# Sums of answers in the last pass shared by GpSimd and VectorE, and two stage heads re-ordered

**Profiler page.** The page is one execution under the profiler, slowest core; times in us unless marked ns, Lnnn a source line. Parts: engine busy times, 40 slices in busy tenths (PEclk is TensorE's granted clock), DMA queues, the critical chain, the costliest instruction groups (busy, mean ns, idle before and its releaser), DMA issues. The chain is left out here.

```text
span 3262.3 us, 62953 instructions
## 1 busy us (share of the span) xinstructions
PE 2761.6 (85%) x17098; PEld 1963.6 (60%) x17099; DVE 1987.7 (61%) x3658; ACT 1300.7 (40%) x2735; POOL 1072.1 (33%) x1447
## 2 busy tenths in 40 slices
PE   5998999999898958877888888869999999809992
PEld 4666666666666637765666666644555555408992
DVE  3656656565666647864555555557777777536664
ACT  2554555545455522212222121214555555524442
POOL 4334243433434221115555555520111111122225
PEclk8999999999999978999999999988999999959996
DMA  2111111111111121121111101022222222053225
GB/s 63 35 30 41 41 27 38 30 38 30 41 33 28 34 76 33 39 84 56 33 32 32 32 21 30 24 62 75 68 66 64 64 64 65 27 158 95 74 71 198
DMA packets 146409, 175.43 MB, mean 54 GB/s; under 512 B 21130, under 2 KB 109730, under 8 KB 145570
## 3 DMA queue, kind: packets, MB, share of 16 engines
q1 hardware_dynamic: 135076, 149.89, 16.0%
q0 software_dynamic: 6912, 18.96, 1.5%
q10 hardware_dynamic: 4224, 4.19, 0.4%
HBM read 90.83 MB, written 37.06 MB: 39 GB/s over the span
## 5 line engine op out<-in xcount | busy, mean ns | idle before, releaser
L560 ACT ACTIVATE soft_probs<-soft_ps_s,soft_mx 128x512 f32<-128x512 f32 x512 | 347.9, 685 | 394.9 <-DVE soft_mx L479 370.6
L479 DVE TENSOR_REDUCE soft_mx<-soft_ps_s 128x1 f32<-128x512 f32 x512 | 329.3, 685 | 236.8 <-PE soft_ps_s L389 224.2
L1807 DVE TENSOR_REDUCE mla_mx<-mla_ps_s 128x1 f32<-128x512 f32 x512 | 334.7, 685 | 135.8 <-PE mla_ps_s L1660 135.7
L1918 ACT ACTIVATE mla_pt<-mla_ps_t 128x512 f32<-128x512 f32 x512 | 289.9, 596 | 269.1 <-PE mla_ps_t L1672 266.9
L389 PE MATMUL soft_ps_s<-soft_ks,soft_qs 128*128 128x512 f32 x1024 | 309.0, 421 | 14.7 <-ACT soft_probs L560 14.7
L398 PE MATMUL soft_ps_p<-ident,soft_probs 128*128 128x128 f32 x2048 | 266.4, 273 | 11.7 <-DVE soft_mx L479 8.5
L398 PEld LDWEIGHTS soft_ps_p<-ident,soft_probs 128*128 128x128 f32 x2048 | 236.5, 140 | 46.4 <-DVE soft_mx L479 10.7
L389 PEld LDWEIGHTS soft_ps_s<-soft_ks,soft_qs 128*128 128x128 f32 x1024 | 170.6, 189 | 148.5 <-issue 58.8
L489 DVE COPY soft_pt<-soft_ps_p 128x512 f32<-128x512 f32 x256 | 175.5, 686 | 137.4 <-PE soft_ps_p L398 132.3
L407 PE MATMUL soft_ps_a<-soft_pt,soft_v 128*64 128x512 f32 x1024 | 251.5, 613 | 0.0
L1660 PE MATMUL mla_ps_s<-mla_stack,mla_pad 128*128 128x512 f32 x512 | 240.4, 477 | 9.2 <-DMA mla_pad<-mla_stack 7.2
(11 more groups left out here) (359 smaller groups left out, 6686.5 us busy)
## 6 DMA issues: line engine op xcount, KB each, us to landing
soft_rrep<-inverse SPq DMA_DIRECT2D x128, 128.0 KB, 2.9
mla_pad<-mla_stack SPq DMA_DIRECT2D x256, 64.0 KB, 2.0
moe_xt<-by_expert SPq DMA_DIRECT2D x72, 129.0 KB, 2.1
soft_ks<-soft_ks SPq DMA_DIRECT2D x64, 128.0 KB, 2.3
decay_ks<-decay_ks SPq DMA_DIRECT2D x64, 128.0 KB, 2.4
raw<-in_L_ffn_w SPq DMA_DIRECT2D x16, 512.0 KB, 8.1
mla_stack<-mla_yh SPq DMA_DIRECT2D x128, 64.0 KB, 2.1
soft_xc<-in_L_attn_x SPq DMA_DIRECT2D x8, 512.0 KB, 4.4
```

The costliest lines, as they stand in the source:

```text
L479: op = vv.tensor_reduce(out=mx[:, h, t:t + 1], in_=ps_s[:, s_bank(4 * h + t), :], axis=AX.X, op=ALU.max, negate=True)
L560: op = nc.scalar.activation(probs[:, h % 2, t, :], ps_s[:, s_bank(4 * h + t), :], ACT.Exp, bias=mx[:, h, t:t + 1], scale=1.0, accum_out=rs ...
L1807: op = vv.tensor_reduce(out=mx[:, a, t, s:s + 1], in_=ps_s[:, (16 * a + 4 * t + s) % S_BANKS, :], axis=AX.X, op=ALU.max, negate=True)
L1918: op = nc.scalar.activation(pt[:, t % 2, s, :], ps_t[:, s % 2, :], ACT.Exp, scale=KPH ** -0.5)
```

**Starting point.**

| what | before |
|---|---|
| time, median of 3 runs | 3260.53 us (3259.99 to 3265.68) |
| profiled execution, its time | 3264.03 us |
| its span | 3262.3 us |
| busy share PE / DVE / ACT / POOL | 85% / 61% / 40% / 33% |
| feed-forward stage, first load issued | 1195.5 us |
| expert stage, first load issued | 2888.1 us |
| last pass, first load of answers issued | 3206.0 us |

**Computes.**

```python
def _L0_ffn_ref(x, ln_gamma, ln_beta, fc1_q, fc1_scales, fc1_bias, fc2_q, fc2_scales, fc2_bias):
    h = layernorm(x) * ln_gamma + ln_beta
    w1 = _dequant(fc1_q, fc1_scales, G)          # (q - 128) * scales, per group of 128 rows
    y = _silu(h.reshape(-1, H) @ w1 + fc1_bias)
    w2 = _dequant(fc2_q, fc2_scales, G)
    z = y @ w2 + fc2_bias
    return residual + 0.5 * z.reshape(residual.shape)

# experts: combine is nonzero for the two best experts of a row
h1 = jax.nn.gelu(jnp.einsum('bsd,edf->ebsf', mla_out, w1) + b1[:, None, None, :], approximate=False)
h2 = jnp.einsum('ebsf,efd->ebsd', h1, w2) + b2[:, None, None, :]
moe_out = jnp.einsum('bse,ebsd->bsd', combine, h2)
return hs + 0.3 * moe_out
```

**Modification.** In the feed-forward stage the first batch is loaded ahead of the weights, VectorE takes the statistics, the normalising and the transposed copies of that batch in between the steps that build the weights, and the subtraction that makes the low part of the second weights goes from GpSimd to VectorE. In the expert stage the load of the broadcast biases and the copy of blank rows are issued ahead of the weight pieces, the small bias rows after four of them, and the first eight tile fetches ahead of the last six pieces. In the last pass GpSimd adds the two answers of the even batches only; for odd batches VectorE adds the doubled residual to the first answer and then the second answer.

```diff
@@ -1226,9 +1226,9 @@
                         hold(sp, *dve_s.at(i, "N", t))
                         sp.dma_start(x_out[bass.ds(index, 1), P * t:P * t + P, :].rearrange("o p d -> p (o d)"), outt[:, t % 2, :]).then_inc(stored[t % 2], 16)
 
+                load((0, 0), 0)
                 sp.dma_start(qi1[:, :, :], q1.rearrange("(k p) n -> p k n", p=P)).then_inc(first_in, 16)
                 sp.dma_start(sc1[:, :, :].rearrange("p k n -> p (k n)"), s1.rearrange("k n -> (k n)").partition_broadcast(P)).then_inc(first_in, 16)
-                load((0, 0), 0)
                 sp.dma_start(gb[:, :, :], gamma_beta).then_inc(bias_in, 16)
                 sp.dma_start(b1c[:, :], b1).then_inc(bias_in, 16)
                 sp.dma_start(b2r[:, :], b2.partition_broadcast(P)).then_inc(bias_in, 16)
@@ -1284,14 +1284,21 @@
             def _(dve):
                 dve_s.start(dve)
 
-                dve.wait_ge(first_in, 32)
-                nc.vector.scalar_tensor_tensor(out=flat(sc1), in0=flat(qi1), scalar=-128.0, in1=flat(sc1), op0=ALU.add, op1=ALU.mult).then_inc(scaled, 1)
-                dve.wait_ge(bias_in, 48)
-                nc.vector.tensor_scalar(b2r[:, :], b2r[:, :], 0.5, None, ALU.mult).then_inc(bias_halved, 1)
-                dve.wait_ge(hi_split, 1)
-                nc.vector.tensor_tensor(flat(w1l), flat(sc1), flat(w1h).bitcast(F32), ALU.subtract).then_inc(first_split, 1)
-                dve.wait_ge(second_in, 32)
-                nc.vector.scalar_tensor_tensor(out=flat(sc2), in0=flat(qi2), scalar=-128.0, in1=flat(sc2), op0=ALU.add, op1=ALU.mult).then_inc(scaled, 1)
+                def first_weights():
+                    dve.wait_ge(first_in, 32)
+                    nc.vector.scalar_tensor_tensor(out=flat(sc1), in0=flat(qi1), scalar=-128.0, in1=flat(sc1), op0=ALU.add, op1=ALU.mult).then_inc(scaled, 1)
+
+                def first_low():
+                    dve.wait_ge(bias_in, 48)
+                    nc.vector.tensor_scalar(b2r[:, :], b2r[:, :], 0.5, None, ALU.mult).then_inc(bias_halved, 1)
+                    dve.wait_ge(hi_split, 1)
+                    nc.vector.tensor_tensor(flat(w1l), flat(sc1), flat(w1h).bitcast(F32), ALU.subtract).then_inc(first_split, 1)
+
+                def second_weights():
+                    dve.wait_ge(second_in, 32)
+                    nc.vector.scalar_tensor_tensor(out=flat(sc2), in0=flat(qi2), scalar=-128.0, in1=flat(sc2), op0=ALU.add, op1=ALU.mult).then_inc(scaled, 1)
+                    dve.wait_ge(hi_split, 2)
+                    nc.vector.tensor_tensor(flat(w2l), flat(sc2), flat(w2h).bitcast(F32), ALU.subtract).then_inc(second_split, 1)
 
                 def steps(i, run):
                     for key in run:
@@ -1351,7 +1358,16 @@
                             op = nc.vector.tensor_scalar(outt[:, t % 2, :], r[:, t % 2, :], mv[:, t % 2, 0:1], rstd[:, t % 2, :], ALU.subtract, ALU.mult)
                         op.then_inc(dve_s.sem(key), 1)
 
-                turns(dve, steps, ahead["vector"], dve_o)
+                kinds = lambda *which: [k for k in ahead["vector"] if k[0] in which]
+                steps(FIRST, kinds("BX", "GX"))
+                first_weights()
+                steps(FIRST, kinds("NX"))
+                first_low()
+                steps(FIRST, kinds("HT", "XH", "XL", "XB"))
+                second_weights()
+                with dve.Fori(0, BATCH - 1) as i:
+                    steps((i, 0), dve_o)
+                steps((BATCH - 1, 0), [k for k in dve_o if not is_ahead(k)])
 
             @block.scalar
             def _(act):
@@ -1396,13 +1412,7 @@
                             op = nc.gpsimd.tensor_tensor(rstd[:, t % 2, :], vare[:, t % 2, :], const["minus_half"][:, :], ALU.pow)
                         op.then_inc(pool_s.sem(key), 1)
 
-                steps(FIRST, ahead["gpsimd"])
-
-                hold(pool, hi_split, 2)
-                nc.gpsimd.tensor_tensor(flat(w2l), flat(sc2), flat(w2h).bitcast(F32), ALU.subtract).then_inc(second_split, 1)
-                with pool.Fori(0, BATCH - 1) as i:
-                    steps((i, 0), pool_o)
-                steps((BATCH - 1, 0), [k for k in pool_o if not is_ahead(k)])
+                turns(pool, steps, ahead["gpsimd"], pool_o)
 
 
 
@@ -2092,20 +2102,19 @@
                     hold(sp, lo_split, c - RAW + 1)
                     sp.dma_start(*piece_load(w, raw, e, n)).then_inc(staged[c % RAW], 16)
 
-                for c in range(RAW, RAW + 4):
-                    stage(c)
+                sp.dma_start(bias_h[:, :, :], w["biases"][:, 0:F].partition_broadcast(P)).then_inc(bias_in, 16)
                 hold(sp, small_in, 16 * 6)
                 sp.dma_start(by_expert[E_ * ROOM:E_ * ROOM + E_ * P, :].rearrange("(e p) n -> p e n", p=P), w["blank"][1].bitcast(F32)).then_inc(bias_in, 16)
                 hold(sp, bias_split, 2)
                 for r, part in enumerate((hi_b, lo_b)):
                     sp.dma_start(bias_parts[r], part.bitcast(F32)).then_inc(parts_out, 16)
-                for c in range(RAW + 4, len(pieces)):
+                for c in range(RAW, RAW + 4):
                     stage(c)
-                    if c == RAW + 7:
-                        hold(sp, parts_out, 32)
-                        hold(sp, cleared, 1)
-                        sp.dma_start(bias_y[0:2, :, :].bitcast(F32), bias_parts).then_inc(bias_in, 16)
-                        sp.dma_start(bias_h[:, :, :], w["biases"][:, 0:F].partition_broadcast(P)).then_inc(bias_in, 16)
+                hold(sp, parts_out, 32)
+                hold(sp, cleared, 1)
+                sp.dma_start(bias_y[0:2, :, :].bitcast(F32), bias_parts).then_inc(bias_in, 16)
+                for c in range(RAW + 4, RAW + 6):
+                    stage(c)
                 hold(sp, tails_in, 16 * E_)
                 hold(sp, table_step, TABLE)
                 hold(sp, bias_in, 48)
@@ -2119,6 +2128,8 @@
 
                 for n in range(U):
                     fetch(0, n)
+                for c in range(RAW + 6, len(pieces)):
+                    stage(c)
                 hold(sp, lo_split, len(pieces))
                 for b in range(RAW):
                     sp.dma_start(x_part(b).rearrange("p (t d) -> p t d", d=D), x_in[b].rearrange("(t p) d -> p t d", p=P)).then_inc(staged[b], 16)
@@ -2272,9 +2283,15 @@
                 for b in range(BATCH):
                     x = b % RAW
                     dve.wait_ge(staged[x], 16 * (len(pieces) // RAW) + 16 * (b // RAW) + 16)
-                    dve.wait_ge(added, b + 1)
-                    vv.scalar_tensor_tensor(out=y_part(b, 1), in0=x_part(b), scalar=2.0, in1=y_part(b, 0), op0=ALU.mult, op1=ALU.add).then_inc(summed, 1)
-                    dve.wait_ge(summed, b + 1)
+                    if b % 2 == 0:
+                        dve.wait_ge(added, b // 2 + 1)
+                        vv.scalar_tensor_tensor(out=y_part(b, 1), in0=x_part(b), scalar=2.0, in1=y_part(b, 0), op0=ALU.mult, op1=ALU.add).then_inc(summed, 2)
+                    else:
+                        dve.wait_ge(tile_in[b], DONE + 32)
+                        vv.scalar_tensor_tensor(out=y_part(b, 0), in0=x_part(b), scalar=2.0, in1=y_part(b, 0), op0=ALU.mult, op1=ALU.add).then_inc(summed, 1)
+                        dve.wait_ge(summed, 2 * b + 1)
+                        vv.tensor_tensor(y_part(b, 1), y_part(b, 0), y_part(b, 1), ALU.add).then_inc(summed, 1)
+                    dve.wait_ge(summed, 2 * b + 2)
                     for t in range(TT):
                         vv.bn_stats(st6[:, b % 2, t, :], y_part(b, 1)[:, D * t:D * t + D]).then_inc(stats, 1)
                     if b >= 2:
@@ -2340,7 +2357,7 @@
 
                 add(0)
                 for b in range(BATCH):
-                    if b + 1 < BATCH:
+                    if b % 2 and b + 1 < BATCH:
                         add(b + 1)
                     hold(pool, means, TT * (b + 1))
                     nc.gpsimd.tensor_scalar(vare[:, b % 2, :, :], mv[:, b % 2, :, 1:2], EPS, None, ALU.add).then_inc(eps_done, 1)
```

**Forecast.** The prediction took three places, feed-forward head, expert head and tail, as serial, so that what each loses the end gains: 12, 5 and 5 us, sum 22 us, giving 3238 us, range 3229 to 3249.

**After the run.** Run time stayed within half a per cent, down by 0.27%.

The kernel after took 3253.91 us in the median of 9 executions (3246.52 to 3259.42) against 3261.38 us before (9 executions, 3259.99 to 3267.24): ratio 0.9973, 95% interval 0.9961 to 0.9984, so 0.27% faster. Measured once more beside other kernels it took 3253.97 us (11 executions) against 3261.46 us, ratio 0.9976 (0.9967 to 0.9985). The profiled execution took 3246.52 us, the shortest of its nine; its span is 3244.8 us.

The account below looks back on a forecast made before the run.

Parts of the forecast that it names:

- feed-forward head: Start of the feed-forward stage: with scales about 1.4 us later, the serial rest ends about 1222.7 instead of 1234.65, gain 12 us.
- expert head: Start of the expert stage: moving 2 MB of biases into the DMA gap frees about 5.5 us; gain 5 us.
- last pass: Tail of the kernel: half of GpSimd's adds go to VectorE at 1.2 us each; gain 5 us.
- the fetches ahead of the last six pieces take part back: Expert stage start: early tile fetches return part of the gain from moved biases and blank copy; no size given.
- strongest way to no gain: Bias rows land at 2920, last six pieces 4 us later, feed-forward keeps 4 us gain, tail transfer-bound: 3260 us.
- a pair costs about 8.5 instead of 10.7: Last pass: with half the adds on VectorE, two batches take about 8.5 us instead of 10.7.
- late answers would limit the gain: Last pass: answers arrive until about 3243, then the last batch's chain of some 13 us follows, so gain is 5 us.

**Why the prediction was wrong.**

It forecast a gain of 22 us, 12 from the feed-forward head, 5 from the expert head and 5 from the last pass; the kernel gained 7.5 us. **The main cause is the expert head:** the change filled one gap of the transfers and opened another, so a forecast gain of 5 us became a loss of about 2. With all weight pieces put back ahead of the fetches, and nothing else altered, the kernel took 3244.4 us, 18.0 us less than the kernel before beside it. Of the 14.5 us that were missing, the profiles put 7.3 on the expert head and 2.5 on the last pass; some 5 us stay open.

**The feed-forward head, forecast 12 us: right.** The first cast of the main loop was forecast at 1222.7 and stands at 1222.08 in the profile (1234.65 before). This part alone made the kernel 12.1 us faster (ratio 0.9963, 0.995 to 0.9977, which is 7.5 to 16.3 us). The four normalising operations fell from 5.55 to 1.38 us once GpSimd no longer split the second weights beside them. In the kernel before they began at 1218.79, and GpSimd's timeline has the split just ahead of them:

```profile
1218.72 4.50 POOL L1402 TENSOR_TENSOR ffn_w2l<-ffn_sc,ffn_w2h 128x2048 fp32r<-128x2048 f32 x1
```

The Trainium skill, "SBUF — State Buffer", section "SBUF: two separate sides", says that GpSimd shares one pair of ports with those operations of VectorE that run in a two-port mode or read two inputs from SBUF, under an exclusive lock: the one that starts later waits for the whole instruction. The trace agrees: the 5.55 us are the 4.4 us until GpSimd's subtraction ended and 1.1 us more.

**The expert head, forecast 5 us gained: wrong in sign.** The step that failed is "the fetches ahead of the last six pieces take part back", which was left without a size: they took back more than the rest gave. The eight fetches take 8.12 us to issue, and the last six of the 16 weight pieces stand behind them on SyncE's queue. ScalarE stood idle for 8.86 us at that point, the DMA engines at a share of 0.47 to 0.56 in place of over 1. All pieces must be split before ScalarE touches a tile, so early fetches help nothing: TensorE took up the first tile at 2903.44, ScalarE only at 2921.65. First load to first expert product went from 51.4 to 52.7 us (53.2 in a second profile), and the tiles behind it from 266.5 to 267.5. With the pieces first it was 45.8 us and 266.4. Biases and blank copy in the gap are thus worth some 5.6 us, near what was forecast; the order of the fetches took back about 7. The forecast had named much of this course as its strongest way to no gain, with the last six pieces issued after 2928 and landing 4 us later. They were issued 38.1 us after the stage's first load, which is 2926.2 in the times of the kernel before, and the last piece was cast 1.3 us later than there.

The fetches also waited for the small bias rows, which stood in the queue behind the 2 MB of biases and the 1 MB copy (8 KB took 11.58 us to land, and the load that brings them back 7.19). But the rows landed at 2899.58, some 0.3 us after the queue had issued the pieces ahead of the fetches, and the kernel with the pieces first sends the rows the same way: this wait cost little. The bulk had another price: the first piece that is loaded within the stage was cast 22.7 us after the stage's first load in place of 19.3 (22.7 to 23.2 in the four profiles with the bulk ahead, 19.2 to 19.5 in the four without). The Trainium skill, "DMA: Bandwidth & Descriptors", section "Queues, rings and completion order", says that each DMA engine takes descriptors of a ring in their order. The trace fits this: the 8 KB, issued 1.4 us behind the copy, landed 11.58 us later.

**The last pass, forecast 5 us: 2.5 (56.3 to 53.7 us, and 53.6 to 53.8 in all five profiles with this part).** The step that failed is "a pair costs about 8.5 instead of 10.7": it costs 9.6 to 9.9. The additions on VectorE do take 1.22 us, as forecast. But GpSimd's short chain of an even batch runs beside them: its first step of 128x4 elements took 1.04 us in place of 0.23, the next 1.89 in place of 1.76, and the chain 4.2 us in place of 3.0. One addition of 2.35 us and two chains of 3.0 would make the 8.4 us that the forecast had; with one chain of 4.2 they make 9.6. VectorE's timeline in the last pass of the kernel after, with the idle time in brackets, shows both sides:

```profile
3208.85 1.23 DVE L2288 SCALAR_TENSOR_TENSOR moe_w1l<-raw,moe_w1h 128x1024 f32<-128x1024 f32 x1 [2.42 <-POOL moe_w1h L2356]
...
3211.77 1.23 DVE L2291 SCALAR_TENSOR_TENSOR moe_w1h<-raw,moe_w1h 128x1024 f32<-128x1024 f32 x1
...
3213.03 1.22 DVE L2293 TENSOR_TENSOR moe_w1l<-moe_w1h,moe_w1l 128x1024 f32<-128x1024 f32 x1
```

GpSimd's step begun at 3212.04 ended at 3213.08, just as VectorE's operation ended at 3213.00. And VectorE stands idle 2.42 us for the addition that GpSimd begins only when its chain is done: addition, even batch and chain form a loop. The forecast also held that late answers would limit the gain: this limit was not met, as behind the first addition no wait of GpSimd or VectorE ends on a load of answers.

**What stays open.** The three places give 12.2 - 2.3 + 2.5 = 12.4 us by the profiles; the medians show 7.5 and, measured again, 7.5 (intervals by the ratios 5.2 to 12.7 and 4.9 to 10.8). The feed-forward re-order with the shared sums, the expert head left in its old order, gave 10.1 us (5.9 to 14.0), and the feed-forward re-order alone 12.1, so the medians do not settle a sum of the parts to within some 4 us. Stages that the change does not touch move too. The decaying attention took 718.1 us before, 717.9 in a second kernel with the old feed-forward head, and 719.3 to 722.7 in the six profiles with the new one. The stretch of one turn of it in the kernel before, with the granted clock ahead of the last two columns:

```profile
1525.60:1611.20 85.60, 75.22 (x498) 55.61 (x496) 48.20 (x77) 17.56 (x32) 44.69 (x63) 0.98 0.11 32
```

The same turn in the kernel after:

```profile
1509.95:1597.15 87.20, 76.43 (x498) 56.21 (x496) 48.17 (x77) 17.55 (x32) 44.96 (x63) 0.96 0.11 31
```

VectorE and GpSimd do the same work in both, and the turn takes 1.6 us more at the lower clock. Over the whole stage the granted clock reads 0.96 in both kernels, so the clock is not shown to make the 4.3 us between them. The latent attention went the other way, 715.8 to 711.9. And the feed-forward stage as a whole lost 17.3 us in the profiled execution and not 12.2, since three turns of the kernel before had a fall of the clock, 4.3 us over 27.3 a turn. Single executions of the kernel after lie up to 13 us apart: those at 3246.5 and 3248.2 us had a mean granted clock of 0.945 and 0.943, those at 3258.9 and 3259.4 us 0.940. Only short executions were profiled (3246.5 and 3248.9 us), so where the others lose their time was not seen. Keeping TensorE at the full clock through the feed-forward loop left a spread of 8.9 us (3246.0 to 3254.9). That the shifted start makes the clock fall more often later is argued, not shown.

**What to carry to other kernels.**

A gap in the transfers at a stage's start can be worth filling: moving 3 MB into it gave 5.6 us here. Keep issue work whose result nobody can use yet behind the loads that hold everything up: eight early fetches took back some 7 us here. Before blaming a wait on a small transfer, look when the queue would have come to the next instruction anyway: a round trip of 16 KB that took 19 us delayed the fetches by some 0.3 us. Before sharing work between VectorE and GpSimd, price what the other engine's small operations cost beside it, not alone. Where the gains are some tenths of a per cent, sum the stages of more than one profile, and expect untouched stages to move by a few us.

**What the runs showed of the hardware that was not expected.**

A store of 8 KB took 11.58 us to land behind 3 MB on the same queue. While a copy from DRAM to DRAM of 1 MB and GpSimd's indirect stores of blank rows were in the queues, the DMA engines were busy at a share of 1.12 and moved 209 GB/s, where in the stretches behind, with loads of weight pieces, they moved 333 and 357 GB/s at 1.00 and 1.04; how much of this is the copy's is not shown. And one kernel's executions spread by 13 us in 3254, with mean granted clocks from 0.939 to 0.945.
